# Power-of-two scales, blocked vector recurrences and earlier chunks in an eigenvalue search

## What was changed

In the count, the maximum of a segment's last values is taken from the rows before its end, between other operations, and the scale is a power of two made by bit operations on the exponent in place of a reciprocal. The eigenvector recurrence runs for all 16 blocks of eight rows at once, from two unit starts each; a serial step per block then makes the true starts, with a power-of-two scaling after every second block, and a product gives all rows. The perceptron's chunks are spread over segments 3 to 23 of the 24, two in odd and one in even segments. The last channel statistics of the first block, and the affine that follows from them, run inside the second block, between its setup operations and between rows 1 to 20 of the first pass.

```diff
             householder(v, reflect, lambda t: link.enter(t, PER * HT, 3), lambda: link.leave(PAIRS + 1))
-            for r in range(5):
-                background(PAIRS + 2, r, "b")
...
-    BEATS = 2 * SEGS
+    STATED, REFINED, OPEN = 4, 11, 3
+    CHUNK, MEANS = {}, {}
+    for g in range(OPEN, PASSES * SEGS):
+        CHUNK[g] = tuple(range(sum(map(len, CHUNK.values())), CHUNKS))[:1 + g % 2]
+        for n, c in enumerate(CHUNK[g]):
+            if c:
+                MEANS[(g + n, SEG // 2 - 1 if n else SEG - 1)] = c - 1
...
+            def channel_mean(c):
+
+                v.wait_ge(B["wsum"], (PAIRS - 1) * (2 * PAIR) + (c + 1))
+                nc.vector.tensor_scalar(w_nm[:, c:c + 1], w_sum[:, c:c + 1], -1.0 / CH, None, ALU.mult).then_inc(B["wm"], 1)
...
-            batchnorm_affine(nc, v, link, st1, T["bn1"], T["L0_g1"], T["L0_be1"], T["L0_b1"], 2, var_ready, sd_ready, tmp, -1.0)
-            v.sem_inc(affine, 1)
+            def after_step(i):
...
+                if i in (STATED + 1, STATED + 2):
+                    k = i - STATED - 1
+                    v.wait_ge(B["wsq"], PAIRS * (2 * PAIR))
+                    link.mark(nc.vector.bn_aggr(tmp["mv"][:, 2 * k:2 * k + 2], st1[:, k, :]))
+                if i == STATED + 3:
+                    nc.vector.tensor_scalar(q, var, EPS, None, ALU.add).then_inc(var_ready, 1)
+                if i == REFINED:
+                    v.wait_ge(sd_ready, 1)
+                    link.mark(nc.vector.reciprocal(r, sd))
...
+                if i == REFINED + 9:
+                    nc.vector.tensor_tensor(T["bn1"][:, 1, 0:2], m, T["L0_be1"][:, 0:2], ALU.add).then_inc(affine, 1)
...
+                    scaled = seg < SEGS - 1 and t >= SEG - 2
...
+                    if scaled and t == SEG - 2:
+                        link.mark(nc.vector.tensor_reduce(resc[:, :, :], Rs[:, t:t + 2, :, :].rearrange("p t k n -> p k n t"), AX.X, ALU.max, apply_absolute_value=True))
+                    if scaled and t == SEG - 1:
+                        link.mark(nc.vector.tensor_scalar(resc[:, :, :], resc[:, :, :], TINY, None, ALU.max))
...
-                        link.sync(1)
+                        link.sync(1 + scaled)
...
-                    if turn and t % 4 == 3:
-                        output_mean((turn - 1) * BEATS + i // 4 - 2)
+                    if turn == 0:
+                        after_step(i)
+                    if t in (SEG // 2 - 1, SEG - 1):
+                        output_mean(MEANS.get((turn * SEGS + seg, t)))
...
+                    if scaled:
+                        link.sync(2)
+                        link.mark(nc.vector.tensor_scalar(resc[:, :, :].bitcast(I32), resc[:, :, :].bitcast(I32), EXPONENT, EXPONENT, ALU.bitwise_and, ALU.bitwise_xor))
                     link.sync()
                     if seg < SEGS - 1:
                         v.sem_inc(segment_ready, 1)
-                        link(nc.vector.tensor_reduce(resc[:, :, :], Rs[:, t + 1:t + 3, :, :].rearrange("p t k n -> p k n t"), AX.X, ALU.max, apply_absolute_value=True))
-                        link(nc.vector.tensor_scalar(resc[:, :, :], resc[:, :, :], TINY, None, ALU.max))
-                        link(nc.vector.reciprocal(resc[:, :, :], resc[:, :, :]))
...
-            for i in range(P):
-                s, t = i // SEG, i % SEG
-                link.mark(nc.vector.tensor_tensor(g2[:, :], R2[:, s, t, :], n2[:, i, :], ALU.mult))
-                link(nc.vector.tensor_tensor(h2b[:, :], R2[:, s, t + 1, :], a2[:, i, :], ALU.mult))
-                link(nc.vector.tensor_tensor(R2[:, s, t + 2, :], g2[:, :], h2b[:, :], ALU.add))
...
+            for t in range(SEG):
+                both = [P, 2, NSEG, 2]
+                link.mark(nc.vector.tensor_tensor(g2[:, t % 2, :, :, :], F[:, :, t, :, :], nv[:, None, :, t, :].broadcast_to(both), ALU.mult))
+                link.sync(1)
+                link(nc.vector.tensor_tensor(h2b[:, :, :, :], F[:, :, t + 1, :, :], av[:, None, :, t, :].broadcast_to(both), ALU.mult))
+                link.mark(nc.vector.tensor_tensor(F[:, :, t + 2, :, :], g2[:, t % 2, :, :, :], h2b[:, :, :, :], ALU.add))
+            link.sync()
+            for s in range(NSEG - 1):
+                link(nc.vector.tensor_tensor(ends[:, :, :, :], F[:, :, SEG:SEG + 2, s, :], start[:, :, None, s, :].broadcast_to([P, 2, 2, 2]), ALU.mult))
+                link(nc.vector.tensor_tensor(start[:, :, s + 1, :], ends[:, 0, :, :], ends[:, 1, :, :], ALU.add))
+                if s % 2:
...
+                if s in (4, 10):
+                    output_mean(CHUNKS - 2 + s // 10)
+            link(nc.vector.tensor_tensor(FS..., F..., start..., ALU.mult))
+            link(nc.vector.tensor_tensor(R2[:, :, :, :], FS[:, 0, :, :, :], FS[:, 1, :, :, :], ALU.add))
...
-            for s in range(NSEG):
-                link.mark(nc.vector.reciprocal(rr[:, s * SEG:(s + 1) * SEG, :], rz[:, s, 1:SEG + 1, :]))
...
+            link(nc.vector.reciprocal(rv, rz[:, 1:SEG + 1, :, :]))
+            link(nc.vector.tensor_tensor(gv, rz[:, 2:SEG + 2, :, :], rv, ALU.mult))
```

More of the change, by code:

```diff
@@ L36 @@
 TINY = 1e-30
+EXPONENT = 0x7F800000
 POINTS = 64
@@ L658, in _ @@
                 reflect(PAIRS + 1, r)
-            for r in range(4):
-                background(PAIRS + 2, r)
         @block.tensor
@@ L728, in _ @@
             householder(t, reflect)
-            for r in range(3):
-                for after in "xq":
-                    background(PAIRS + 2, r, after)
     TD = sb("TD", [P, 2 * P]); TE = sb("TE", [P, 2 * P]); ae = sb("ae", [P, P]); rad = sb("rad", [P, P])
@@ L742, in eigenvectors @@
     resc = sb("resc", [P, 2, POINTS]); lam = sb("lam", [P, 1])
-    R2 = sb("R2", [P, NSEG, SEG + 2, 2]); a2 = sb("a2", [P, P, 2]); n2 = sb("n2", [P, P, 2]); g2 = sb("g2", [P, 2]); h2b = sb("h2b", [P, 2])
-    rz = sb("rz", [P, NSEG, SEG + 2, 2]); rho = sb("rho", [P, P, 2]); rr = sb("rr", [P, P, 2])
+    R2 = sb("R2", [P, SEG + 2, NSEG, 2]); a2 = sb("a2", [P, P, 2]); n2 = sb("n2", [P, P, 2]); g2 = sb("g2", [P, 2, 2, NSEG, 2]); h2b = sb("h2b", [P, 2, NSEG, 2]); start = sb("start", [P, 2, NSEG, 2]); ends = sb("ends", [P, 2, 2, 2]); far = sb("far", [P, 2])
+    rz = sb("rz", [P, SEG + 2, NSEG, 2]); rho = sb("rho", [P, P, 2]); rr = sb("rr", [P, P, 2])
     gam = sb("gam", [P, P]); gmin = sb("gmin", [P, 1]); pre = sb("pre", [P, P]); oh = sb("oh", [P, P])
@@ L762, in eigenvectors @@
     CHUNKS = TURNS * LANES
-    BEATS = 2 * SEGS
-    assert (PASSES - 1) * BEATS == CHUNKS
+    STATED, REFINED, OPEN = 4, 11, 3
[5 more added lines that the diff above has]
+                MEANS[(g + n, SEG // 2 - 1 if n else SEG - 1)] = c - 1
+    assert sum(map(len, CHUNK.values())) == CHUNKS and REFINED + 9 < OPEN * SEG
     tmp = {k: sb(f"bn1_{k}", [P, 4]) for k in ("mv", "q", "r", "m", "sd")}
@@ L775, in _ @@
             link = Link(v, step2)
+            def channel_mean(c):
+                v.wait_ge(B["wsum"], (PAIRS - 1) * (2 * PAIR) + (c + 1))
+                nc.vector.tensor_scalar(w_nm[:, c:c + 1], w_sum[:, c:c + 1], -1.0 / CH, None, ALU.mult).then_inc(B["wm"], 1)
             link.mark(nc.vector.tensor_tensor(TD[:, 0:P], A, ident, ALU.mult))
             nc.vector.tensor_tensor(TD[:, P:2 * P], A, SUB[:, :], ALU.mult).then_inc(masked_ready, 1)
+            channel_mean(0)
             v.wait_ge(rows_ready, 1)
@@ L784, in _ @@
             link(nc.vector.tensor_tensor(dn[:, :], TE[:, 0:P], rad[:, :], ALU.subtract))
+            channel_mean(1)
             link.mark(nc.vector.tensor_reduce(lim[:, 0:1], up[:, :], AX.X, ALU.max))
@@ L791, in _ @@
             link(nc.vector.reciprocal(lim[:, 6:7], lim[:, 5:6]))
+            channel_mean(2)
             link.mark(nc.vector.tensor_scalar(d[:, :], TE[:, 0:P], lim[:, 3:4], lim[:, 6:7], ALU.subtract, ALU.mult))
@@ L803, in _ @@
             link.sync()
-            batchnorm_affine(nc, v, link, st1, T["bn1"], T["L0_g1"], T["L0_be1"], T["L0_b1"], 2, var_ready, sd_ready, tmp, -1.0)
-            v.sem_inc(affine, 1)
+            def after_step(i):
+                mean, var = tmp["mv"][:, 0:4:2], tmp["mv"][:, 1:4:2]
+                q, r, m, sd = (tmp[n][:, 0:2] for n in ("q", "r", "m", "sd"))
+                if i == 1:
+                    channel_mean(3)
+                if i == STATED:
+                    v.wait_ge(B["wm"], PAIRS * (2 * PAIR))
+                    link.mark(nc.vector.tensor_copy(st1[:, :, :].rearrange("p j (q s) -> p j q s", s=3)[:, :, (PAIRS - 1) * PAIR:PAIRS * PAIR, 1],
+                                                    w_nm[:, :].rearrange("p (l j) -> p j l", l=PAIR)))
+                if i in (STATED + 1, STATED + 2):
[7 more added lines that the diff above has]
+                    link.mark(nc.vector.reciprocal(r, sd))
+                if i == REFINED + 1:
+                    link.mark(nc.vector.tensor_tensor(r, r, q, ALU.mult))
+                if i == REFINED + 2:
+                    link.mark(nc.vector.tensor_tensor(sd, sd, r, ALU.add))
+                if i == REFINED + 3:
```

(106 more changed lines are left out.)

## The program it belongs to

```python
# first layer: perceptron with batch statistics
agg = jnp.einsum('nm,bmd->bnd', A_hat, features)
x = agg.reshape(-1, d)
h = jax.nn.relu(_batchnorm(x @ W1.T + b1, g1, be1))
out = _batchnorm(h @ W2.T + b2, g2, be2)
...
# third layer: eigenvectors of the normalised Laplacian
deg = jnp.sum(A, axis=0) + jnp.sum(A, axis=1) - jnp.diagonal(A)
L_norm = d_inv_sqrt[:, None] * (jnp.diag(deg) - A) * d_inv_sqrt[None, :]
_, U = jnp.linalg.eigh(L_norm)
agg = jnp.einsum('mn,bnd->bmd', U.T, features)
```

## Where the time went without the edit

| what | us |
|---|---|
| median of three runs | 2311.25 (2309.93 to 2312.65) |
| the profiled execution, its own time / its span | 2307.04 / 2305.3 |
| last update of the reflections on VectorE starts | 600.64 |
| first operation of the second block on VectorE | 607.93 |
| affine of the batch statistics on VectorE | 614.47 to 618.83 |
| rows of first, second, third pass start | 619, 697, 773 |
| VectorE waits for the total of the first, third pass | 5.45, 5.80 |
| vector recurrences of 128 rows on VectorE | 849.44 to 923.57 |
| 16 reciprocals and 16 products behind them | 924.46 to 927.88 |

### Its profile

One profiled execution on the slowest core, in us unless ns is written; L12 is line 12 of the kernel. 1 busy time (PEld: TensorE's weight loads), 2 busy tenths in 40 slices (PEclk: granted clock), 3 DMA queues, 4 the chain that ended last, 5 costly groups with the idle time before them and its releaser, 6 DMA issues. The chain is left out here.

```text
span 2305.3 us, 35751 instructions
## 1 busy us (share of the span) xinstructions
PE 1837.3 (80%) x9135; PEld 1428.0 (62%) x9135; DVE 1742.1 (76%) x7369; ACT 1208.3 (52%) x2947; POOL 116.7 (5%) x335
## 2 busy tenths in 40 slices
PE   3688899888439960499936999999589998999998
PEld 3566676666314320355625777777478887898887
DVE  5899999999889888766756655665377777777776
ACT  0255555555226760377623555555366666666665
POOL 0001110110000000000002111110000000000000
PEclk6555555555559985699978999999789999999998
DMA  4100000000000000000000000000201001101100
GB/s 125 42 1 0 0 0 0 0 0 0 1 1 1 1 1 0 1 2 3 3 11 10 19 27 18 18 18 27 83 1 37 10 28 37 37 1 37 37 19 19
DMA packets 29404, 38.99 MB, mean 17 GB/s; under 512 B 2749, under 2 KB 21886, under 8 KB 28030
## 3 DMA queue, kind: packets, MB, share of 16 engines
q1 hardware_dynamic: 29310, 37.88, 5.0%
HBM read 20.57 MB, written 17.30 MB: 16 GB/s over the span
## 5 line engine op out<-in xcount | busy, mean ns | idle before, releaser
L1646 ACT ACTIVATE ls_g<-ls_gates,ls_lbias 128x256 f32<-128x256 f32 (+2 forms) x624 | 304.0, 563 | 111.9 <-PE ls_gates L1608 57.5
L1575 PE MATMUL ls_gates<-ls_Xhi,ls_Wih_hi 128*128 128x256 f32 (+2 forms) x624 | 215.7, 357 | 65.0 <-DVE ls_Xhi L1745 45.8
L1575 PE MATMUL ls_gates<-ls_Xhi,ls_Wih_lo 128*128 128x256 f32 (+2 forms) x624 | 211.9, 352 | 0.0
L1575 PEld LDWEIGHTS ls_gates<-ls_Xhi,ls_Wih_hi 128*128 128x128 f32 x624 | 128.3, 206 | 78.8 <-DVE ls_Xhi L1745 50.2
L644 ACT ACTIVATE eig_mu<-eig_pS,tiny 128x1 f32<-128x1 f32 x126 | 32.9, 261 | 245.2 <-PE eig_pS L714 240.4
L1575 PE MATMUL ls_gates<-ls_Xlo,ls_Wih_hi 128*128 128x256 f32 (+2 forms) x624 | 142.9, 347 | 0.2
L721 PE MATMUL eig_pP<-IAQ,eig_u 128*128 128x128 f32 x252 | 95.7, 480 | 49.3 <-DVE eig_u L492 47.4
L1397 ACT ACTIVATE g_lane<-g_B 128x512 f32<-128x512 f32 x128 | 74.3, 593 | 115.7 <-PE g_B L1472 64.0
L1575 PEld LDWEIGHTS ls_gates<-ls_Xhi,ls_Wih_lo 128*128 128x128 f32 x624 | 128.3, 206 | 8.6
L1692 ACT ACTIVATE ls_g<-ls_c 128x512 f32<-128x512 f32 (+2 forms) x144 | 70.2, 487 | 115.7 <-DVEq L1731 115.7
L686 PE MATMUL eig_pD<-big,L_W 128*128 (+1 forms) x256 | 123.9, 586 | 2.5 <-ACT eig_pD L612 2.4
(11 more groups left out here) (467 smaller groups left out, 5039.7 us busy)
## 6 DMA issues: line engine op xcount, KB each, us to landing
rest<-x SPq DMA_DIRECT2D x16, 512.0 KB, 2.6
ls_xr<-rest SPq DMA_DIRECT2D x8, 1024.0 KB, 4.8
out<-ls_xr SPq DMA_DIRECT2D x16, 512.0 KB, 3.2
raw_Wih<-in_Wih SPq DMA_DIRECT2D x1, 1024.0 KB, 4.9
raw_Whh<-in_Whh SPq DMA_DIRECT2D x1, 1024.0 KB, 6.8
scratch<-g_lane SPq DMA_DIRECT2D x32, 16.0 KB
g_lane<-scratch SPq DMA_DIRECT2D x1, 512.0 KB, 3.8
L_W<-in_L_W SPq DMA_DIRECT2D x2, 128.0 KB
```

What stands on the lines that cost most here:

```text
L1575: return nc.tensor.matmul(G[l][:, q, 0:n].rearrange("p (w b) -> p w b", b=LB), Wx[w][:, w0 + q * P:w0 + (q + 1) * P], view(X(i, l, part), ...
L1646: return nc.scalar.activation(g[l][GATE[q]][:, 0:n], G[l][:, GATE[q], 0:n], ACT.Tanh if q == "g" else ACT.Sigmoid, bias=bias[:, (skip - 1) ...
```

## A guess before measuring

The prediction took VectorE to set the time inside the search, with TensorE close behind in the second pass. Terms of -57, -25, -6.5 and +3 us, about -86 us, gave 2226 us, range 2213 to 2242.

## Measured

The edit saved 3.6% of the run time.

The changed kernel takes 2227.49 us (median of four runs, 2226.57 to 2230.03) against 2310.59 us before: a ratio of 0.9643, 95% interval 0.9627 to 0.9660, or 83.1 us less. The profiled execution took 2230.03 us, its span is 2228.3 us; VectorE is busy 75% of it, TensorE 83%, ScalarE 54%.

A forecast was written before the change was run, and what follows sets the result against it.

The forecast's parts named there:

- eigenvector recurrence and the reciprocals behind it: Vector recurrences after the search: 18 us replace 74.1, and one reciprocal with one product saves 1.2 us: -57 us.
- scales at the segments' ends, in the rows of the passes: Segment boundaries, 2.40 us each beyond their rows: without the reciprocal some 1.2 us stay, 21 x 1.2 = -25 us.
- longer ends of the passes: Waits at the ends of the three passes grow by about 1 us each, giving back +3 us.
- moved channel statistics and affine: Tail of the reflections loses about 6 us; affine operations moved between rows save 0.5 us.
- the reason why VectorE still leads: Later passes of the search: TensorE has about 50 us of work against VectorE's 59 us.
- The rival of the forecast: TensorE granted 0.50 clock in all three passes: search 312 us instead of 230, kernel about 2330 us; chance of slower 0.02.

## Afterwards

### Why the prediction was right, and where its terms were off

The forecast was 2226 us in a range of 2213 to 2242, and the kernel took 2227.5 us against 2310.6 before. "The search" below is the time from VectorE's last update of the reflections to its first operation behind the eigenvectors: 343.0 us before and 260.1 us after, so that 82.9 us of gain can be split by terms.

| term of the forecast | forecast, us | traces, us |
|---|---|---|
| eigenvector recurrence and the reciprocals behind it | -57 | -57.6 |
| scales at the segments' ends, in the rows of the passes | -25 | -19.7 |
| longer ends of the passes | +3 | +2.4 |
| moved channel statistics and affine | -6.5 | -8.1 |
| sum | -85.5 | -82.9 |

The main cause is the eigenvector recurrence, and its term was right. The forecast let 74.1 us of a serial chain on VectorE become 18 us, and the reciprocals behind it 1.2 us less. In the traces setup and recurrence go from 75.18 to 18.84 us and the part behind them becomes 1.21 us shorter, 57.6 us of the 82.9 us. With the serial recurrence alone put back the kernel took 2283.4 us, and the search 56.8 us more. The way to the term was right too: a step on 64 elements (in each of the 128 partitions) takes 0.53 us (two waits on an operation of 0.22 us), one on two elements took 0.47 us, and the joins of blocks run from 828.30 to 840.01 us, 11.7 us, as counted. What is paid there is a wait for the operation before, not elements: a dependent operation on two elements starts 0.19 us after the one that it needs, an independent one 0.08 us after the last. The Trainium skill, "Vector Engine (DVE) Microarchitecture Reference", section "Measured stream behaviour on trn2", gives 1.04 ns per column and about 75 ns per instruction for operations that overlap. The trace agrees: a product took 826 ns for 640 elements and 493 ns for 320, which is 1.04 ns for each element more, and independent starts are 80 ns apart. The dependent start of 190 ns is more than twice that.

The moved channel statistics were given 6 us for the pause and 0.5 us for the affine. The pause fell from 7.29 to 0.67 us, and the setup with the affine from 11.33 to 7.59 us, of which the additions between the rows of the first pass took back 2.3 us. With statistics and affine alone put back the search took 8.4 us more. Both terms were right in kind and together 1.6 to 2 us small.

The term that was mis-sized is "scales save 25 us". What a boundary between two segments costs beyond its rows fell from 2.40 to 1.31 us, 1.1 and not 1.2 us, which is 23 us for 21 boundaries. Against that stand five new waits of VectorE for a chunk's column sums between the rows, 2.1 us, which the forecast put at nothing. The rows of the three passes became 17.4 us shorter, or 19.7 us without the additions of the affine that now lie between them. The 3 us given back at the ends of the passes were right: the ends grew by 2.4 us. So scales and ends, forecast at 22 us, gave 17.3 us. The statistics and the recurrence gave about 2 us more than forecast, and that the whole came out so near is in part luck.

Nor do the 17.3 us belong to the scales alone. With the old scales alone put back the search took only 12.4 us more, because the rows became 19.3 us longer but the ends 6.9 us shorter. Behind the last row of a pass, ScalarE's signs and TensorE's sums take 4.1 to 5.4 us in any case. In the changed kernel, of the 20.4 us that VectorE waits at three ends, 12.7 us are this, and 7.7 us pass before ScalarE, which still waits for TensorE with a chunk, begins the signs; with the old scales put back these 7.7 us are 0.3 us. Faster rows leave less time for the chunks, and part of the gain comes back as a wait.

The spread of the chunks over all three passes had no term of its own in the forecast; it served only as the reason why VectorE still leads (50 us of TensorE against 59 us in a later pass; the trace has 51.95 against 59.10 us). It was worth 10.2 us: with two chunks in each segment of the later passes put back alone, TensorE was busy 63.84 of 67.10 us in a pass, a segment took 9.05 us where VectorE needs 7.7 us, and VectorE waited 17 times, 11.2 us, for ScalarE and through it for TensorE. Scales and spread pay together: the search took 277.4 us with both as before, 270.3 us with the new scales, 272.5 us with the spread, 260.1 us with both.

The rival of the forecast, a TensorE that is granted only half its clock with fewer chunks per segment, did not come about: the later passes were granted 0.96 and 0.97, the first one 0.81 where it had 0.50 without chunks.

Two things remain open. Why the stages behind the search, which were not changed, differ by up to 8 us from trace to trace was not tried. And the recurrence was put back with its 15 scalings, so that no run tells what the fewer scalings give of the 57 us.

### What to carry to other kernels

A serial linear recurrence on small tiles pays for waits between dependent operations; run it as short blocks from unit starts, side by side in one instruction, and join them with one small step per block. When the leader of a stage is made faster, look first at what runs beside it: that work must be moved to where an engine idles, or part of the gain turns into a wait at the next point where the engines meet. Split such a wait into the chain that is always there and the time by which an engine comes late, since the work beside the leader acts on the second (here 7.7 against 0.3 us). To see which parts of a compound change pay, put back one at a time and two together, and compare the stretch of the trace where they act beside the whole time.

### What the runs showed of the hardware

- A reciprocal on VectorE took 953 ns for 128 elements and 1753 ns for 256, that is 6.25 ns per element, six times the slope of a product (0.29 us for 128, 0.43 us for 256); an instruction with two bit operations on 128 integers took 222 ns and gives the power of two that a scaling needs.
- An operation placed between others costs less than its duration: a reduction of 0.42 us delayed the next operation by 0.33 us, a maximum of 0.23 us by 0.14 us.
- TensorE's granted clock was 0.50 (the lower level, 1.2 GHz) in a first pass of counting alone, with TensorE busy 20.46 of 68 us, and 0.81 with eight chunks in the same pass, as a mean of both levels: 0.50 from 616 to 632 us, where the first chunk begins (629.97), and 1.00 from 640 us to the end of the rows. The same pair of matmuls of a chunk took 2.05 us at 629.97 and 1.02 us at 639.62. In the reflections before, from 580 to 600 us, it was 0.50 as well, with TensorE busy 18.31 of 20 us.
- The chain from ScalarE's signs over TensorE's differences to the sums took 4.1 us where TensorE was granted 1.00 and 5.4 us where it was granted 0.50 (end of the first pass in the kernel before).
